# Second feed-forward, gated attention and zone experts as one interleaved stage over chunks of 512 tokens

## What was changed

One function `middle` takes the place of `f1_`, `a2_` and `f2_`, with no barrier between them. It lists all pieces of work of the three layers with a place in time each, counted in tanh steps, sorts the list, and every engine walks the same list in that order. The experts' chunk c is placed beside the tanh steps of chunk c + 1. The tanh takes up to four text positions of 512 tokens (2048 columns) in one instruction; for three steps in four GpSimd has added the text's projection before, and for the fourth ScalarE makes four tanh of 512 columns with a bias. The reductions of one step go to four groups of 32 rows. The down products are single float32 matmuls, so h is no longer split. An expert's output is multiplied by its routing weight where it is added to x, every two pieces. The gate is applied to x from the mean and the inverse deviation.

```diff
-        def gate_attention(n):
-            RING = 8
-            ring = [R(n + f"ring{i}", [P, S]) for i in range(RING)]
...
-            order = [(t, e) for r in range(32) for e in range(KT) for t in (r, r + 32, r + 64) if t < S2]
-            n_ord = len(order)
...
-                        for half in range(2):
-                            ins = eng.matmul(bank(RHO_BANK[b] + half)[32 * q:32 * q + 32], wide[:, e, 31 - r:63 - r],
-                                             ring[(n_ord * b + k) % RING][:, half * CN:(half + 1) * CN],
-                                             start=r == 0 and e == 0, stop=(t, e) == (last_of[q], KT - 1))
-                        ins.then_inc(rho_added, 1)
...
-                        c = b * S2 + t
-                        eng.activation(ring[(n_ord * b + k) % RING][:], fT[b][:, e, :], ACT.Tanh, bias=txt[:, e, c:c + 1]).then_inc(tanh_done, 1)
...
+        def middle():
+            RING = 4
+            ring = [top(f"a2_ring{i}", [P, 4, CN]) for i in range(3)]
...
+            lnx = R("m_lnx", [P, CT, D])
+            lnT = [R(f"m_lnT{i}", [P, KT, CN], F32R) for i in range(2)]
+            lnT_lo = [R(f"m_lnT_lo{i}", [P, KT, CN], F32R) for i in range(2)]
+            h = [R(f"m_h{i}", [P, CN]) for i in range(4)]
+            th = [R(f"m_th{i}", [P, CN]) for i in range(2)]
...
+            def group(k):
+                r, e = k // 2, k % 2
+                return e, r, [(q, 20 * q + r) for q in range(4) if 20 * q + r < S2]
+            def ahead_of_tanh(k):
+                return k % 4 != 3
...
+            def F1(c):
+                return {0: -60, 1: -48}.get(c, (c - 2) * 19 + 1)
+            F1_STEP = {0: 1, 1: 1, 2: 2.3, 3: 2.3}
+            def F3(c):
+                return 40 * (c + 1) + 8
+            for c in range(NC):
+                put_normalise(1, c, F1(c) - (6 if c < 2 else 3), 0.5)
+                for m in range(NG1):
+                    at = F1(c) + F1_STEP[c] * m
+                    put(at, "up1", c, m)
+                    put(at + 0.2, "relu1", c, m)
+                    put(at + 2 * F1_STEP[c] + 0.1, "down1", c, m)
+                put(F1(c) + 10 * F1_STEP[c] + 0.3, "add1", c)
+                A = 40 * c
+                early = 46 if c == 0 else 9
+                gap = 1.2 if c == 0 else 0.7
+                put_normalise(2, c, A - early + (10 if c == 0 else 0), gap)
+                for e in range(KT):
+                    put(A - early + (10 if c == 0 else 0) + (4 + e) * gap, "feat", c, e)
+                    put(A - early + (10 if c == 0 else 0) + (4.3 + e) * gap, "take_feat", c, e)
+                for k in range(NGR):
+                    if ahead_of_tanh(k):
+                        put(A + k - 1.5, "pre", c, k)
+                    put(A + k, "tanh", c, k)
+                    put(A + k + 1.2 + (0.9 if k < 2 else 0), "rho", c, k)
+                A += 40
+                put(A + 1.0, "take_rho", c)
+                put(A + 1.4, "turn_rho", c)
+                put(A + 1.7, "soft", c)
+                put(A + 2.4, "exp2", c)
+                put(A + 2.9, "dots", c)
+                put(A + 3.9, "gate", c)
+                put(A + 4.2, "apply", c)
+                put_normalise(3, c, A + 5.4, 0.5)
+                put(A + 7.4, "logits", c)
+                put(A + 7.6, "tanh_logits", c)
+                for m in range(NG3):
+                    at = F3(c) + 2.5 * m
+                    put(at, "up3", c, m)
+                    put(at + 1.0, "act3", c, m)
+                    put(at + 1.3, "mul3", c, m)
+                    put(at + 5.1, "down3", c, m)
+                    if m % 2:
+                        put(at + 6.2, "add3", c, m // 2)
+                put(F3(c) + 0.5, "turn_logits", c)
+                put(F3(c) + 0.8, "zone", c)
+                put(F3(c) + 1.5, "exps3", c)
+                for k in range(8):
+                    put(F3(c) + 2.0 + k * 0.9, "route", c, k)
+            for k in range(4):
+                for j in range(2):
+                    put((F3(0) - 5 if k == 0 else F3(0) + 10 * k - 8) + j, "hi3", k, j)
+                    put((F3(0) - 5 if k == 0 else F3(0) + 10 * k - 8) + j + 0.5, "lo3", k, j)
+            order.sort()
+            order = [(name, c, k) for _, _, name, c, k in order]
...
+                    elif name == "down1":
+                        j = NG1 * c + k
+                        eng.wait_ge(h1_full, j + 1)
+                        for q in range(CT):
+                            if k == 0 and c and q % 2 == 0:
+                                eng.wait_ge(o_freed, 2 * c - 1 + q // 2)
+                            ins = eng.matmul(bank(O0 + q // 2, D * (q % 2), D), h[j % 4][:, P * q:P * q + P], d1[:, k, :],
+                                             start=k == 0 and q % 2 == 0, stop=k == NG1 - 1, skip_group_check=True)
+                            if k == NG1 - 1 and q == 1:
+                                ins.then_inc(o_ready, 1)
+                        ins.then_inc(h_used, 1)
...
+                    elif name == "rho":
+                        e, r, ts = group(k)
+                        i = NGR * c + k
+                        eng.wait_ge(tanh_done, i + 1)
+                        if k == 0 and c:
+                            eng.wait_ge(rhoT_taken, c)
+                        for q, t in ts:
+                            last = (20 if q < 3 else S2 - 60) - 1
+                            ins = eng.matmul(bank(RHO)[32 * q:32 * q + 32], wide[:, e, 31 - r:63 - r], ring[i % RING][:, q, :],
+                                             start=k == 0, stop=r == last and e == KT - 1)
+                        ins.then_inc(rho_done, 1)
...
+                    elif name == "up3":
+                        j = NG3 * c + k
+                        if k == 0:
+                            eng.wait_ge(misc_freed, turned(c, 3))
+                        if c == 0 and k % 4 == 0:
+                            eng.wait_ge(w3_lo_done, k // 4 + 1)
+                        if j == 0:
+                            eng.wait_ge(h1_full, NG1 * NC)
+                        if j >= 2:
+                            eng.wait_ge(h3_full, j - 1)
+                        for ready, b0, w in ((g_ready, G0, "g"), (u_ready, U0, "u")):
+                            for kt in range(KT):
+                                ins = matmul_split(eng, bank(b0 + j % 2), w3_hi[w][:, kt, P * k:P * k + P], w3_lo[w][:, kt, P * k:P * k + P],
+                                                   lnT[c % 2][:, kt, :], lnT_lo[c % 2][:, kt, :], kt == 0, kt == KT - 1)
+                            ins.then_inc(ready, 1)
...
+                    elif name == "down3":
+                        j = NG3 * c + k
+                        o = NC + E * c + k // 2
+                        eng.wait_ge(h3_full, j + 1)
+                        for q in range(CT):
+                            if k % 2 == 0 and q % 2 == 0:
+                                eng.wait_ge(o_freed, 2 * o - 1 + q // 2)
+                            ins = eng.matmul(bank(O0 + q // 2, D * (q % 2), D), h[j % 4][:, P * q:P * q + P], d3[:, k, :],
+                                             start=k % 2 == 0 and q % 2 == 0, stop=k % 2 == 1, skip_group_check=True)
+                            if k % 2 == 1 and q == 1:
+                                ins.then_inc(o_ready, 1)
+                        ins.then_inc(h_used, 1)
...
+                    elif name == "tanh":
+                        e, r, ts = group(k)
+                        i = NGR * c + k
+                        to = ring[i % RING]
+                        if ahead_of_tanh(k):
+                            eng.wait_ge(pre_done, pre_no[c, k] + 1)
+                            eng.activation(to[:, 0:len(ts), :], to[:, 0:len(ts), :], ACT.Tanh).then_inc(tanh_done, 1)
+                            continue
+                        eng.wait_ge(misc_freed, feature(c, KT - 1))
+                        if i >= RING:
+                            eng.wait_ge(rho_done, i - RING + 1)
+                        for q, t in ts:
+                            col = c * CN // S * S2 + t
+                            ins = eng.activation(to[:, q, :], fT[c % 2][:, e, :], ACT.Tanh, bias=txt[:, e, col:col + 1])
+                        ins.then_inc(tanh_done, 1)
...
+                    elif name == "pre":
+                        e, r, ts = group(k)
+                        i = NGR * c + k
+                        eng.wait_ge(misc_freed, feature(c, KT - 1))
+                        if i >= RING:
+                            eng.wait_ge(rho_done, i - RING + 1)
+                        if c == 0 and k == 0:
+                            eng.wait_ge(tab_done, 7)
+                        for q, t in ts:
+                            col = c * CN // S * S2 + t
+                            ins = eng.tensor_scalar(ring[i % RING][:, q, :], fT[c % 2][:, e, :], txt[:, e, col:col + 1], None, ALU.add)
+                        ins.then_inc(pre_done, 1)
...
```

(274 more changed lines are left out.)

325 lines of the change are left out of this document (173 added, 152 removed).

## The program it belongs to

```python
def _L1_ffn_ref(hidden_states, W1, b1, W2, b2):          # HIDDEN 256, INTER 1024
    h = jax.nn.relu(jnp.einsum('bsh,hi->bsi', hidden_states, W1) + b1)
    return jnp.einsum('bsi,ih->bsh', h, W2) + b2

def _L2_xattn_ref(features, masks, textual_features, q_masks, Ws, W, w, b, Wcw, bcw, Wcb, bcb):
    txt_proj = jnp.einsum('btd,de->bte', textual_features, Ws)      # 77 text positions
    feat_proj = jnp.einsum('bfd,de->bfe', features, W)
    h = jnp.tanh(txt_proj[:, None, :, :] + feat_proj[:, :, None, :] + b[None, None, :, :][..., 0, :])
    rho = jnp.einsum('bftd,d->bft', h, w[:, 0])
    rho = rho + (1.0 - qm)[:, None, :] * NEG
    att = jax.nn.softmax(rho, axis=-1)
    txt_h = jnp.einsum('bft,btd->bfd', att, textual_features)
    w_s = jnp.tanh(jnp.einsum('bfd,od->bfo', txt_h, Wcw) + bcw)
    b_s = jnp.tanh(jnp.einsum('bfd,od->bfo', txt_h, Wcb) + bcb)
    return w_s * features + b_s

def _L2_ffn_ref(x, Wg, Wu, Wd, Wr, temperature):          # 8 experts of 256
    weights = _routing_weights(x, Wr, temperature)        # sigmoid, zone, top 2 as a fallback
    gate = jnp.einsum('btd,edi->beti', x, Wg)
    up = jnp.einsum('btd,edi->beti', x, Wu)
    h = jax.nn.silu(gate) * up
    e_out = jnp.einsum('beti,eid->betd', h, Wd)
    return jnp.einsum('bte,betd->btd', weights, e_out)

x = x + _L1_ffn_ref(_layernorm(x, axis=-1), ...)
x = x + _L2_xattn_ref(_layernorm(x, axis=-1), mask_BxS_ff1, ctx_1024, mask_BxS2_ik0, ...)
x = x + _L2_ffn_ref(_layernorm(x, axis=-1), ...)
```

## Where the time went without the edit

| | us |
|---|---|
| median of 3 runs | 1877.45 (1875.57 to 1878.79) |
| the profiled execution, its span | 1876.3 |
| `f1_`: from about 735 to about 867 | 132 |
| `a2_`: from about 867 to about 1212 | 345 |
| `f2_`: from about 1212 to about 1568 | 356 |

### One profiled run, no edit

One profiled execution on the slowest core, in us unless ns is written; L12 is line 12 of the kernel. 1 busy time (PEld: TensorE's weight loads), 2 busy tenths in 40 slices (PEclk: granted clock), 3 DMA queues, 4 the chain that ended last, 5 costly groups with the idle time before them and its releaser, 6 DMA issues.

```text
span 1876.3 us, 24600 instructions
## 1 busy us (share of the span) xinstructions
PE 1606.7 (86%) x8395; PEld 1189.2 (63%) x8396; DVE 1048.0 (56%) x1993; ACT 792.0 (42%) x1169; POOL 537.5 (29%) x361
## 2 busy tenths in 40 slices
PE   6778869999977996998999999759999996788755
PEld 6667757888766885885333333248888884678623
DVE  4688865666666886332000110286545546799786
ACT  2222232222223443224999999633222222232274
POOL 1344453222214555341000000045222221355402
PEclk9899989999998998899999999979999998899966
DMA  6322020000001000003000000000000001000001
GB/s 220 136 68 67 27 90 1 1 0 0 0 1 48 1 0 20 1 0 139 1 0 1 0 1 0 0 23 1 1 1 0 0 0 49 1 1 0 1 1 45
DMA packets 33387, 44.39 MB, mean 24 GB/s; under 512 B 11787, under 2 KB 29325, under 8 KB 30758
## 3 DMA queue, kind: packets, MB, share of 16 engines
q1 hardware_dynamic: 33318, 43.48, 6.9%
HBM read 41.37 MB, written 2.10 MB: 23 GB/s over the span
## 4 chain that ended last, share of the span: by engine, by line
PE 43%; issue 24%; DVE 19%; POOL 8%; ACT 4%; DVEq 1%; DMA 1%; POOLq 1%; SPq 0%; ACTq 0%
PE psum L1568 17%; PE psum L272 6%; POOL f_h_lo L1201 6%; PE psum L273 5%; PE psum L274 5%; DVE f_lnx L896 2%; DVE a_sm L734 2%; DVE a_sc L715 2%; PE psum L486 1%; PE psum L478 1%; PE psum L628 1%; POOL a_sc L839 1%; PE psum L646 1%; ACT a_pr L813 1%; DVE a_pT_lo L682 1%
## 5 line engine op out<-in xcount | busy, mean ns | idle before, releaser
L1604 ACT ACTIVATE a_ring<-a_fT,a_txt 128x1024 f32<-128x1024 f32 x308 | 320.4, 1132 | 0.7 <-PE psum L1568 0.7
L1568 PE MATMUL psum<-a_ring,a_wide 128*32 128x512 f32 x1232 | 316.8, 598 | 1.9 <-ACT a_ring L1604 1.9
L1201 POOL TENSOR_TENSOR f_h_lo<-f_h,f_h_hi 128x512 fp32r<-128x512 f32 x144 | 188.1, 1306 | 452.7 <-ACT f_h_hi L1169 389.0
L1568 PEld LDWEIGHTS psum<-a_ring,a_wide 128*32 128x32 f32 x1232 | 108.1, 109 | 209.5 <-issue 192.3
L1180 ACT ACTIVATE f_th<-psum 128x512 f32<-128x512 f32 x112 | 66.9, 598 | 349.4 <-PE psum L274 349.4
L272 PE MATMUL psum<-f_wd_hi,f_h_hi 128*128 128x256 f32 x576 | 162.7, 283 | 8.4 <-DVE x L1221 5.4
L1254 DVE SCALAR_TENSOR_TENSOR f_h<-f_th,psum 128x512 f32<-128x512 f32 x112 | 77.0, 688 | 166.2 <-PE psum L274 164.4
L273 PE MATMUL psum<-f_wd_lo,f_h_hi 128*128 128x256 f32 x576 | 162.4, 282 | 0.0
L274 PE MATMUL psum<-f_wd_hi,f_h_lo 128*128 128x256 f32 x576 | 162.0, 281 | 0.0
L1616 DVE COPY a_rhoT<-psum 96x512 f32<-96x512 f32 x4 | 2.6, 682 | 282.5 <-PE psum L1568 282.5
L834 POOL TENSOR_TENSOR a_pr<-a_pr,a_rs 128x1232 f32<-128x1232 f32 x48 | 108.1, 2252 | 167.5 <-DVE a_rs L738 167.5
(11 more groups left out here) (265 smaller groups left out, 3572.5 us busy)
## 6 DMA issues: line engine op xcount, KB each, us to landing
a_fs<-in_fside SPq DMA_DIRECT2D x8, 1232.0 KB, 6.3
a_mk<-in_mask SPq DMA_DIRECT2D x4, 616.0 KB, 9.0
a_wk<-in_a_Wk SPq DMA_DIRECT2D x2, 1024.0 KB, 5.0
a_wv<-in_a_Wv SPq DMA_DIRECT2D x2, 1024.0 KB, 7.0
a_wqT<-in_a_WqT SPq DMA_DIRECT2D x2, 1024.0 KB
a_wo<-in_a_Wo SPq DMA_DIRECT2D x2, 1024.0 KB
x<-in_x SPq DMA_DIRECT2D x2, 1024.0 KB, 13.2
f_wg<-in_f_wg SPq DMA_DIRECT2D x1, 2048.0 KB
```

The costliest lines, as they stand in the source:

```text
L1201: eng.tensor_tensor(h_lo[m % 4][:], h[m % 2][:], h_hi[m % 4][:].bitcast(F32), ALU.subtract).then_inc(lo_done, 1)
L1568: ins = eng.matmul(bank(RHO_BANK[b] + half)[32 * q:32 * q + 32], wide[:, e, 31 - r:63 - r], ring[(n_ord * b + k) % RING][:, half * CN:(hal ...
L1604: eng.activation(ring[(n_ord * b + k) % RING][:], fT[b][:, e, :], ACT.Tanh, bias=txt[:, e, c:c + 1]).then_inc(tanh_done, 1)
```

## Timing with the edit

New time over old: 1.0589, so slower.

| | before | changed | ratio (95% interval) |
|---|---|---|---|
| median us | 1877.37 | 1987.48 | 1.0589 (1.0574 to 1.0604) |
| span of the profiled execution | 1876.3 | 1986.3 | |

A forecast was written before the change was run, and what follows sets the result against it. TensorE (534 us) and ScalarE (340 for tanh, some 85 besides) bound the interleaved layers, neither always busy; 80 + 120 + 384 + 20 + 80 make 684 us against 833, 149 less: 1728 us, range 1670 to 1795.

The forecast's parts named there:

- under the pace of ScalarE: GpSimd's new adds, 462 of 512 columns, would take 0.6 to 0.9 us each and not hold back ScalarE.
- the tanh steps: Attention beside experts: first 40 steps 120 us, three times 40 with expert pieces 384, eight without expert work 20.
- freeing GpSimd of splitting the hidden values: On GpSimd: dropping the splitting, 1306 ns each, would pay for its new adds.
- The strongest way to slower: In the tanh stretch: adds of 1.5 us through contention with VectorE, steps of 4.6 us, kernel 1920 us; slower's chance 0.06.
- The surroundings of the steps: In the slower case of 1920 us: 140 us around the 160 tanh steps, 876 us together.
- The rest of the sum: The three layers, stretch by stretch: together 684 us against 833, so 149 less.
- eight steps without expert work: In the attention, after the steps with expert pieces: eight tanh steps alone, 20 us.
- the lead-in: Before the first tanh: weights, first normalisation and two chunks of the feed-forward, 80 us.
- the end: After the tanh steps: softmax, gate and the last expert chunk alone (16 x 4.6), 80 us.
- its busy time: TensorE in the three layers: up products 223 us, down products 173, reductions 103, small work about 35: 534 us.
- Plain float32 down products: In the experts: a down piece goes from 1.4 to 1.8 us, adding 38 us over 96 and saving none.
- The reductions in four groups of 32 rows: On TensorE: 1232 reduction records, 12 per us when it catches up, 103 us.

The follow-up runs named there:

- half the adds: Against the changed kernel: GpSimd prepares two tanh steps in four instead of three, ScalarE does the others with a bias; 1795.29 us in a single run.

## Looking back

### Why the prediction was wrong

**The main cause.** The change puts 464 adds of 128x512 in float32 on GpSimd, ahead of three tanh in four. Each takes 1580 ns, together 722 us in a stretch of 735 us: GpSimd sets the pace of the new stage, and ScalarE's tanh waits 315 us for it. With each add cut to 128 columns (the other columns left out) and the rest of the work kept, the kernel took 1732.2 us instead of 1987.5; with the adds taken away and the bias left to ScalarE, with nothing left out, it took 1743.3 us. Both beat the kernel before (1877.4).

**The step that failed.** The forecast estimated such an add at 0.6 to 0.9 us, "under the pace of ScalarE". This is the term that was mis-sized, by a factor of about two. All of them are 464 x 1.58 = 733 us, against some 280 to 420 by the estimate. The estimate had no row of a float32 scalar add behind it. The nearest row, two float32 inputs of 512 columns at 1306 ns, was treated as an upper bound for a form with one input. It is none: the form with one input was slower, with a constant operand too (1494 ns). By the 1306 ns of that row the adds would have been 464 x 1.306 = 606 us, against 504 to 524 forecast for the tanh steps, and GpSimd would have been seen as the limit. The forecast also said that freeing GpSimd of splitting the hidden values would pay for the adds. That work was 96 subtractions in the three layers, 124 us in all; even at 0.6 us the adds are more than twice that.

**The side that came true was written down.** The strongest way to slower was adds of 1.5 us, tanh steps of 4.6 us and 1920 us in all. Its mechanism and the step (735 / 160 = 4.6 us) were right. The surroundings of the steps were put at 140 us and took 205 (90 ahead, 115 behind), which is the 65 us between 1920 and 1987. It was given a chance of 6% for want of a row, when nothing in the profile spoke against it. It named contention with VectorE as a reason, and that is a small part: with VectorE idle (860 to 900 us) twelve adds in a row took 18.52 us, 1.54 each. Over all 464 the median is 1567 ns and the mean 1580, so the few that took longer, up to 2592 ns, add 6 us together.

**The rest of the sum came out in total, in part by luck.** With short adds the three layers took 684 us (97 + 470 + 117), against a forecast of 684 (80 + 504 + 100, with eight steps without expert work, 20 us, counted at the end; counted with the tanh steps it is 80 + 524 + 80). The parts missed by up to 34 or 54 us each and cancelled: the tanh steps were quicker, the lead-in and the end slower. TensorE paces the stage then, as forecast: its matmuls are over 70% of the chain of waits and GpSimd's adds 3.3%. But its busy time, which holds the latency of records too, was 615 us where 534 was forecast.

**Plain float32 down products save TensorE nothing, as forecast.** A piece of them went from 1.4 us to 1.72, where 1.8 was forecast. Over 96 pieces that is some 29 us more, not 38. In the end of the stage a piece of expert work takes 4.51 us (1630.01 to 1634.52), of which twelve up products, 0.233 us apart, are 2.79 and the four down products 1.72; 4.6 was forecast.

**The reductions in four groups of 32 rows** took 0.11 to 0.12 us a record (24 records in 2.71 us with short adds, 8 in 0.99 us with half the adds), where the forecast put 0.083, and so 1232 of them are 140 to 150 us and not 103. The 0.083 was a misreading: it came from 12 records in a window of one microsecond of the kernel before, but a window counts every record that touches it, and a record lasts 0.6 us. There, records that catch up start three at a time within 0.03 us, every 0.43 us (914.57, 915.03, 915.46), which is seven in a microsecond. With the four groups of the new stage four start together, 0.43 to 0.45 us ahead of the next four. The Trainium skill, TensorEngine Tiling (Array Packing), section Theoretical Speedup, gives up to 4x for a dimension of at most 32. The traces agree: a 512-column float32 record costs 0.43 us with all 128 rows of output, 3.5 to 3.8 times the 0.11 to 0.12 us here.

**What it is not.** The granted clock of TensorE fell from 0.939 (before, whole kernel) to 0.881, and to 0.82 in the tanh stretch, where TensorE's records cover 527 of 735 us. With short adds they cover 442 of 470 us, and the same matmuls were granted 0.97. No run changes the clock alone, so its own share isn't measured. But TensorE wasn't the limit in that stretch: the adds on GpSimd fill 722 of the 735 us, and TensorE and ScalarE waited for them.

### What to carry to other kernels

When work moves to an engine that was idle, price it by count times duration of that very form, type and size, and hold the product against the length of the stage before anything else is summed. Where no row shows the form, the time of a form that looks heavier is no upper bound, and a slower case deserves a real chance. A wider instruction on one engine (here tanh of 2048 columns, 1.9 us, against four of 512 that start 0.64 us apart, 2.55 us) saves 0.65 us a step, while another engine pays 4 x 1.58 us to prepare it. Even with adds cut to a quarter the kernel with wide tanh was only 11 us ahead of the one with narrow tanh and no adds (1732.2 and 1743.3 us).

### What the runs showed of the hardware

- GpSimd's float32 scalar add takes 1580 ns for 512 columns and 624 ns for 128. The line through both has 2.5 ns a column and 305 ns fixed. It is slower than the two-input subtraction of 512 columns (1306 ns in the kernel before). The Trainium skill, GPSIMD Engine Reference, section 3.1 Elementwise, tells of 769 ns measured for 512 elements in the best case, a tight unrolled loop, and puts the slower 2.6 cycles an element down to two inputs. This add has one tensor input and took twice the 769 ns and longer than the two-input form, so neither carries over to it, and the measurement decides.
- GpSimd and VectorE slow each other in some instructions. VectorE's subtraction of 128x1024 float32, with two inputs from SBUF, took 1217 to 1227 ns with GpSimd idle and had a median of 1866 ns beside the adds:

```profile
L1998 DVE TENSOR_TENSOR f_wg_lo<-f_wg,f_wg_hi x4: 1210/1866/1905, 1036.8 to 1165.7; 128x1024 fp32r<-128x1024 f32 x4
```
```profile
L1998 DVE TENSOR_TENSOR f_wg_lo<-f_wg,f_wg_hi x4: 1217/1225/1227, 956.7 to 1040.4; 128x1024 fp32r<-128x1024 f32 x4
```

The first row is of the changed kernel, the second of the one without adds (minimum, median and maximum in ns, then first and last start). The slowing can fall on either side. A subtraction that began at 1042.52 us took its usual 1.21 us, but the add that began just behind it, at 1042.56, took 2592 ns; a subtraction that began at 1115.29, 0.16 us before the end of an add, took 1905 ns, and the next add its usual 1570. In the run with short adds, a VectorE normalisation of 128x256 that began at 820.01, beside the four memsets of the ring on GpSimd, took 7100 ns instead of the median of 407. VectorE's adds to x that read one input from PSUM stayed at a median of 476 ns with and without GpSimd's adds.
